# Attention scores in four row groups of TensorE instead of block-diagonal keys

**Profiler page.** The page is one execution under the profiler, slowest core; times in us unless marked ns, Lnnn a source line. Parts: engine busy times, 40 slices in busy tenths (PEclk is TensorE's granted clock), DMA queues, the critical chain, the costliest instruction groups (busy, mean ns, idle before and its releaser), DMA issues.

```text
span 1908.7 us, 27464 instructions
## 1 busy us (share of the span) xinstructions
PE 1816.9 (95%) x9636; PEld 1625.1 (85%) x9636; DVE 996.6 (52%) x1605; ACT 890.6 (47%) x2267; POOL 445.7 (23%) x488
## 2 busy tenths in 40 slices
PE   6799999999998799999999999999999999999996
PEld 5687787787786589999999999999999999999995
DVE  4777877878877433222224545454454544555441
ACT  3666867867767321111113444444444444444431
POOL 2433433433434102200001111222111222122110
PEclk8899999999999899999999999999999999999998
DMA  5234434434334611312233455555455555555521
GB/s 174 74 80 132 126 83 138 117 87 139 97 106 125 207 63 40 68 67 67 66 132 110 155 160 149 165 150 148 149 148 159 148 151 157 152 158 148 162 40 17
DMA packets 134229, 229.78 MB, mean 120 GB/s; under 512 B 47284, under 2 KB 70936, under 8 KB 134140
## 3 DMA queue, kind: packets, MB, share of 16 engines
q1 hardware_dynamic: 118364, 190.23, 32.3%
q0 software_dynamic: 15776, 38.40, 9.0%
HBM read 170.06 MB, written 45.40 MB: 113 GB/s over the span
## 4 chain that ended last, share of the span: by engine, by line
PE 64%; DVE 1%; ACT 1%; POOL 0%; issue 0%; ACTq 0%
PE psG L80 7%; PE psG L82 7%; PE psG L81 7%; PE psU L82 7%; PE psU L81 7%; PE psU L80 7%; PE psY L80 7%; PE psY L81 7%; PE psY L82 7%; PE psY L1183 1%; DVE h_lo L87 0%; DVE hg L1347 0%; POOL out L1120 0%; ACT h_hi L1221 0%; ACT hg L1245 0%
## 5 line engine op out<-in xcount | busy, mean ns | idle before, releaser
L1245 ACT ACTIVATE hg<-psG 128x384 f32<-128x384 f32 (+1 forms) x192 | 95.3, 496 | 614.6 <-PE psU L82 614.6
L1347 DVE TENSOR_TENSOR hg<-psU,hg 128x384 f32<-128x384 f32 (+1 forms) x192 | 108.2, 563 | 469.5 <-ACT hg L1245 469.5
L80 PE MATMUL psY<-dn_hi,h_hi 128*128 128x512 f32 x584 | 229.6, 393 | 2.1 <-DVE h_lo L87 2.1
L82 PE MATMUL psY<-dn_hi,h_lo 128*128 128x512 f32 x584 | 230.7, 395 | 0.0
L81 PE MATMUL psY<-dn_lo,h_hi 128*128 128x512 f32 x584 | 230.1, 394 | 0.0
L471 ACT ACTIVATE probs<-probs,peak 100x100 f32<-100x100 f32 x512 | 186.4, 367 | 13.4 <-DVE peak L655 12.8
L87 DVE TENSOR_TENSOR gu_lo<-gu_raw,gu_hi 128x1024 fp32r<-128x1024 f32 x135 | 165.6, 1227 | 45.0 <-ACT gu_hi L1221 45.0
L1106 POOL DMA_INDIRECT xg<-after_attention_normed,idx_gather x48 | 49.3, 1027 | 549.6 <-PE psY L1183 529.9
L379 POOL TENSOR_TENSOR probs<-probs,total 100x800 f32<-100x800 f32 x64 | 97.7, 1526 | 328.7 <-DVE total L660 328.6
L87 DVE TENSOR_TENSOR h_lo<-hg,h_hi 128x384 fp32r<-128x384 f32 (+1 forms) x192 | 108.4, 565 | 121.9 <-ACT h_hi L1221 121.9
L1221 ACT ACTIVATE h_hi<-hg 128x384 fp32r<-128x384 f32 (+1 forms) x192 | 101.6, 529 | 128.4 <-DVE hg L1347 128.4
(11 more groups left out here) (171 smaller groups left out, 4465.0 us busy)
## 6 DMA issues: line engine op xcount, KB each, us to landing
gu_raw<-in_wgu SPq DMA_DIRECT2D x135, 512.0 KB, 4.2
dn_raw<-in_wdn SPq DMA_DIRECT2D x136, 256.0 KB, 3.2
craw<-in_ctxT SPq DMA_DIRECT2D x8, 800.0 KB, 5.1
craw<-in_xT SPq DMA_DIRECT2D x8, 800.0 KB, 6.3
xin<-in_x SPq DMA_DIRECT2D x32, 200.0 KB
kbd_hi<-kT_hi SPq DMA_DIRECT2D x128, 50.0 KB, 2.0
kbd_lo<-kT_lo SPq DMA_DIRECT2D x128, 50.0 KB, 2.0
xres<-in_x SPq DMA_DIRECT2D x32, 200.0 KB
```

The source lines that it names most:

```text
L80: nc.tensor.matmul(out, lhs.hi[li], rhs.hi[ri], start=first, stop=False)
L82: return nc.tensor.matmul(out, lhs.lo[li], rhs.hi[ri], start=False, stop=last)
L1245: nc.scalar.activation(hg[:, f % 2, 0:n], G[f % 2][:, 0:n], ACT.Gelu).then_inc(gelu_done, 1)
L1347: nc.vector.tensor_tensor(hg[:, f % 2, 0:n], U[f % 2][:, 0:n], hg[:, f % 2, 0:n], ALU.mult)\
```

**Starting point.**

| what | before |
|---|---|
| median time | 1911.62 us |
| profiled execution | 1910.27 us, its span 1908.7 us |
| TensorE matmul busy | 1816.9 us, 95% |
| VectorE, ScalarE, GpSimd busy | 996.6, 890.6, 445.7 us |
| first and last scores matmul start | 48.4 and 597.2 us |
| issues of the key copies | 128 for the high part, 128 for the low part |

**Computes.**

```python
q = (Q @ WQ.T).reshape(B, Sq, NHEAD, D_K).transpose(0, 2, 1, 3)
k = (K @ WK.T).reshape(B, Skv, NHEAD, D_K).transpose(0, 2, 1, 3)
v = (V @ WV.T).reshape(B, Skv, NHEAD, D_K).transpose(0, 2, 1, 3)
scores = jnp.einsum('bhqd,bhkd->bhqk', q, k) / jnp.sqrt(jnp.float32(D_K))
causal = jnp.tril(jnp.ones((Sq, Skv), dtype=bool))
scores = jnp.where(causal, scores, -jnp.inf)
attn = jax.nn.softmax(scores, axis=-1)
y = jnp.einsum('bhqk,bhkd->bhqd', attn, v)
y = y.transpose(0, 2, 1, 3).reshape(B, Sq, D_MODEL)
return y @ Wfc.T + bfc
```

**Modification.** The block-diagonal tile, its zeroing and its copies are gone. For each chunk the scores are made head by head: 32 contracted rows, 100 columns, each head on its own 32 rows of TensorE and in its own bank of `A` (bank j for head j of each chunk). The heads lie in `probs` in another order, which `slot_of` undoes where they are transposed.

```diff
-        kbd = Halves(ctx, nc, "kbd", [P, KC, HC * SQ])
...
+        def slot_of(c, j):
+
+            return c // 2 * HH + j * (KC // 2) + c % 2
...
-            def place_keys(b):
-                for side, src in ((kbd.hi, kT.hi), (kbd.lo, kT.lo)):
-                    for j in range(HC):
-                        q = slice(DK * j, DK * (j + 1))
-                        sp.dma_start(side[q, :, j * SQ:(j + 1) * SQ].bitcast(f32),
-                                     src[q, :, b * SQ:(b + 1) * SQ].bitcast(f32)).then_inc(kbd_in, 16)
...
-                if has(n) and b < GB - 1:
-                    sp.wait_ge(S_full, n + 1)
-                    place_keys(b + 1)
...
-            pool.memset(kbd.hi[:, :, :].bitcast(f32), 0.0).then_inc(setup, 1)
-            pool.memset(kbd.lo[:, :, :].bitcast(f32), 0.0).then_inc(setup, 1)
...
+                pair = KC // 2 * SQ
                 nc.vector.scalar_tensor_tensor(
-                    scores.rearrange("p (c j) k -> p c (j k)", j=HC),
-                    A[0:SQ, chunks, 0:HC * SQ],
+                    scores.rearrange("p (j c) k -> p j (c k)", j=HC),
+                    A[0:SQ, :, half * pair:(half + 1) * pair],
                     mv1[:, n % (2 * GB), 1:2],
-                    mask[:, :].unsqueeze(1).broadcast_to([SQ, KC // 2, HC * SQ]),
+                    mask[:, 0:pair].unsqueeze(1).broadcast_to([SQ, HC, pair]),
                     ALU.mult, ALU.add).then_inc(masked, 1)
...
-                    h = c * HC + j
+                    h = slot_of(c, j)
...
+            def scores_of(c, tokens):
+
+                for i, (left, right) in enumerate(((qT.hi, kT.hi), (qT.hi, kT.lo), (qT.lo, kT.hi))):
+                    for j in range(HC):
+                        q = slice(DK * j, DK * (j + 1))
+                        last = nc.tensor.matmul(A[0:SQ, j, c * SQ:(c + 1) * SQ], left[q, c, tokens], right[q, c, tokens],
+                                                start=i == 0, stop=i == 2, tile_position=(DK * j, 0))
+                return last
...
-                    pe.wait_ge(kbd_in, KBD * (n + 1))
...
-                        last = product(nc, A[0:SQ, c, 0:HC * SQ], qT, kbd, (slice(None), c, slice(b * SQ, (b + 1) * SQ)),
-                                       (slice(None), c, slice(None)), True, True)
+                        last = scores_of(c, slice(b * SQ, (b + 1) * SQ))
```

More of the change, by code:

```diff
@@ L169, in attention @@
         B_full, B_act, B_dve = sem("B_full"), sem("B_act"), sem("B_dve")
-        kbd_in = sem("kbd_in")
         V_full, v_hi, v_lo = sem("V_full"), sem("v_hi"), sem("v_lo")
@@ L230, in attention @@
         block = ctx.enter_context(nc.Block())
-        KBD = 16 * 2 * HC
         @block.sync
         def _(sp):
-            def place_keys(b):
-                for side, src in ((kbd.hi, kT.hi), (kbd.lo, kT.lo)):
-                    for j in range(HC):
-                        q = slice(DK * j, DK * (j + 1))
-                        sp.dma_start(side[q, :, j * SQ:(j + 1) * SQ].bitcast(f32),
-                                     src[q, :, b * SQ:(b + 1) * SQ].bitcast(f32)).then_inc(kbd_in, 16)
             def load_x(m, slot):
@@ L279, in _ @@
             sp.dma_start(gate_raw[:, :, :], t.gateT.rearrange("(k p) n -> p k n", p=P)).then_inc(gate_in, 16)
-            sp.wait_ge(setup, 5)
-            sp.wait_ge(B_dve, KC)
-            place_keys(0)
             sp.wait_ge(xT_lo, 2)
@@ L310, in step @@
                     load_xraw(g + 2)
[L311 to L314, removed]
                 if isinstance(g, int) and g == NG and b == 2:
@@ L633, in masks @@
                 scores, _ = halves(n, b, half)
-                chunks = slice(half * KC // 2, (half + 1) * KC // 2)
                 if half == 0:
```

**After the run.** About level: a run takes 0.4% more time than it did.

The kernel takes 1919.86 us after the change (median of 7 runs, 1918.04 to 1921.68) against 1912.29 us for the kernel before in the same comparison (7 runs, 1910.78 to 1915.08): 7.6 us more, ratio 1.004 with a 95% interval of 1.0028 to 1.0051. The profiled execution took 1919.51 us, its span is 1918.0 us against 1908.7.

What follows compares the result with a forecast made beforehand. It took TensorE as nearly always busy in attention, with the wait for GpSimd limiting the gain; 4 us from the opening plus 4 to 7 us from 8 batches, near 10 us, gave 1901 us, range 1891 to 1950 us.

Steps and rivals of the forecast that it cites:

- Row groups overlap, 30 to 45 ns per matmul: Attention scores: 48 matmuls in four overlapping row groups take 1.4 to 2.2 us per batch, up to 0.8 us less.
- The rival, 79 ns each and 1948 us: Scores: row groups do not overlap, 3.8 us per batch, 36 us more in all; slower by over 0.2% given 0.32.
- The wait behind the scores takes up what they save: TensorE's wait for GpSimd's normalised probabilities, in some 23 of 32 batches: shorter scores only lengthen it.
- This wait costs nothing more: Same wait for GpSimd, 0.46 us each, 23 making 15.0 us: its lengthening was given no cost.
- The 8 batches that open a group gain up to 0.8 us each: Scores of the 8 batches opening a group: only these gain, about 6 us at best, 4 to 7 us in the sum.
- 4 us from the opening: Opening: TensorE's single wait of 4.2 us for the key copies goes, counted as 4 us.
- Nothing for the mask step: VectorE's mask step reads as many elements as before, so nothing was counted for it.

**Why the prediction was wrong.**

The main cause of the measured outcome (1919.86 us against 1912.29, 7.6 us more): TensorE's granted clock fell to half 14 times between 80 and 600 us, where it never fell before. In most batches the scores are followed by a wait for GpSimd's normalised probabilities. The change cut the scores of a batch from 2.2 to 1.06 us, with a quarter of the columns passing through the array (1200 in place of 4800), and the wait grew from 0.46 to 1.66 us. Behind 14 of the 21 such waits up to 600 us TensorE, with most of the output projection, ran at 1.2 GHz for 3.4 us. A group of four batches took 75.04 instead of 73.05 us. With six full-height matmuls issued ahead of the new scores, as pure filler, the clock fell once, a group took 72.74 us and the kernel 1908.44 us (0.9977 of before, interval 0.9968 to 0.9987). With the scores as 16 full-height matmuls of 100 columns and no row groups the clock fell 11 times and the kernel took 1919.61 us (1.0034). So the falls are shown to be the loss, and row groups are not needed for them; which mix of little work and waiting brings a given fall stays open.

The prediction point by point:

- **Row groups overlap, 30 to 45 ns per matmul: right in kind, too cautious.** The range was a guess below the 79 ns of a transpose, with no row of its own. Four matmuls in row groups take the 0.09 us that one full-height matmul of 100 columns took when it was tried, so 22 ns each. The Trainium skill, page "TensorEngine Tiling (Array Packing)", section "Key Properties", says that different tiles work in parallel; this trace agrees, with a factor of four.
- **The rival, 79 ns each and 1948 us: did not happen.** It was the prediction's only way to the slow side, 36 us more, and the 7.6 us that came had another cause. That 1919.86 us lies inside the stated 1891 to 1950 us is luck: the range reached so far up for a mechanism that did not occur.
- **The wait behind the scores takes up what they save: right.** The same 23 waits came to 41.9 us instead of 15.0; the 22 behind scores took 1.66 us each. In a batch without a fall the chain through VectorE and GpSimd did not move: from the second batch of a group to the third it was 14.3 us before and after.
- **This wait costs nothing more: the step that failed.** The prediction said of the batches with the wait that shorter scores "only lengthen the wait", and priced that at zero. The lengthened wait cost 1.7 us of full-speed time in each of 14 batches. Not all of that reached the end: the fall cost about 0.2 us in the second batch of a group, 1.6 in the third and about 0.5 in the fourth, against the same batches without one. Added up over the 14 falls these come to about 12 us, an estimate near the 11.4 us between the medians of the change and of the kernel with the filler. Of the other 12 us of the 24, later waits took up 7.6: those for `pT_lo`, the low part of the transposed probabilities, which shrank from 14.3 to 6.7 us. The remainder was not traced.
- **The 8 batches that open a group gain up to 0.8 us each: too much.** The sum also took 4 to 7 us from them, although 8 times 0.8 is at most 6.4. The step to the next batch fell from 12.06 to 11.56 us, and with the six full-height filler matmuls a group was 0.3 us shorter than before, not 0.8. Here TensorE reaches the scores before the last chunk of the queries is ready: it waited 1.9 us for `qT_lo` in 7 of these batches, so the scores take 1.5 us from first to last start, not 1.0.
- **4 us from the opening: too much.** The wait of 4.2 us for the key copies went, and the second batch's scores began at 53.80 instead of 58.01 us. But the waits for GpSimd between 30 and 70 us grew from 2.0 to 5.8 us:

```profile
PE psB L782 <- POOL probs L360: 5.8, 2, 3.8
```

  The third batch's scores began at 71.34 instead of 72.86 us: 1.5 us were left of the 4.2.
- **Nothing for the mask step: right.** VectorE is busy 994.6 us after and 996.6 before, and the kernel with the filler, which keeps the new mask step, is faster than before.

Without the falls the gain would have been near the 4 us of the kernel with the filler, itself less than the 10 forecast; with them it is a loss of 7.6.

**What to carry to other kernels.**

A wait of TensorE is not free just because something else ends last. Before shortening TensorE's work ahead of a wait, look at how long the wait will be and how much of the array works around it, and read the granted clock in small windows behind it, not the mean over the kernel: here 0.972 for the whole against 0.985 hid 14 stretches at 0.50. When a kernel with less work gets slower, issuing filler into the gap is a quick test of whether the clock is the reason; a remedy that was not tried here would be to shorten the chain that the wait is for.

**What the hardware showed unexpectedly.**

- A pause of TensorE of 1.66 us behind scores that pass only 1200 columns was followed by half the clock for 3.4 us in 14 of 21 cases; in the other 7 the pause was the same 1.66 us and the clock stayed up. Nearly the same pause (1.53 us) behind six full-height matmuls of 400 columns did so 2 times in a profiled run of the kernel before, and in the changed kernel (1.59 us) 9 times.
- TensorE's busy time does not tell how near the clock is to falling: with half the scores matmuls it was busy 465.99 us of 520 and kept a mean clock of 0.99; after the change it was busy 473.70 us (part of it stretched by the slow clock) and had 0.95.
- At full height one matmul of 100 columns started every 0.09 us; in four row groups and four banks, four started in the same 0.09 us.
